# A five-stage tower kernel on one core: one pick comparison for four tiles, a rank mask made later, and another order of calls on five engines

### Which function is being tuned?

```python
h = embed[(prev * 263 + ids) % 262144] @ proj_w.T
x = layernorm(h)
ci = cumsum(x) / arange(1, 513)                    # running average, by head
dyn, gate = split(ci @ W_pe + b_pe)                # 16 heads, 31 taps each
w = softmax(stt_energy + sigmoid(gate) * dyn)      # over the taps
conv = sum_k w[..., k] * shifted(ci, 30 - k)
v = layernorm(conv @ W_fc.T + x) * gamma + beta
h = h + v
x = layernorm(h)
idx = top_k(x @ w_router, 128)                     # 128 rows of the sequence
sel = x[idx]                                       # sorted by score
a = sel + causal_attention(rmsnorm(sel, g1)) @ W_out.T
out = h + x.at[idx].set(a + gated_ffn(rmsnorm(a, g2)))
```

### What was edited?

There are four parts.

1. `select` makes `pick` for the four tiles with one `tensor_tensor` of 128x512 in place of four `tensor_scalar` of 128x128. `pick_r` goes up once a sequence instead of four times, and PE's `pick_rows` waits once ahead of its first tile instead of before each.
2. The mask's affine select moves out of the setup: POOL clears `over` ahead of the first gather, and builds the mask behind the second gather (`gather_next` of sequence 0). DVE's wait for it moves from the setup to the first `count_above`.
3. Each engine's `step` has its calls in another order.
4. The step labels are moved too, and with them where each engine's loop starts: SP begins a step with `load_rows` 0, POOL with `add_stt` 0 (so that its step t runs `rsqrt1` of sequence t-1), ACT with `cols_out` 3,1, and DVE with `rms1b`, which before came in the middle of a step that began with `att_max` 1. PE begins with `attend` 3 as before.

```diff
             def select(s):
...
-                for j in range(NT):
-                    V.tensor_scalar(pick[:, j, :], iota[:], rank[:, j:j + 1], None, ALU.is_equal)\
-                        .then_inc(pick_r, 1)
+                V.tensor_tensor(pick[:], iota[:].unsqueeze(1).to_broadcast([P, NT, CAP]),
+                                rank[:].unsqueeze(2).to_broadcast([P, NT, CAP]), ALU.is_equal).then_inc(pick_r, 1)
...
             def count_above(s, p, j):
 
                 if j == 0:
+                    if first_of(s):
+                        dve.wait_ge(oset, 2)
...
-                    if some(4 * s):
-                        dve.wait_ge(pick_r, 4 * s)
+                    if some(s):
+                        dve.wait_ge(pick_r, s)
...
+                pe.wait_ge(pick_r, s + 1)
                 for j in range(NT):
-                    pe.wait_ge(pick_r, 4 * s + j + 1)
                     m = T.matmul(bb[0][:, 0:D], pick[:, j, :], x2[p][:, j, :], start=(j == 0), stop=(j == NT - 1))
...
             def gather_next(s):
                 if not isinstance(s, int) or s + 1 < NSEQ:
                     gather(s + 1)
+                if first_of(s):
+                    gp.wait_ge(oset, 1)
+                    G.affine_select(out=over[:].rearrange("p j (t b) -> p j t b", b=NT),
...
+            G.memset(over[:], 0.0).then_inc(oset, 1)
             gather(0)
-            G.memset(over[:], 0.0).then_inc(oset, 1)
-            gp.wait_ge(oset, 1)
...
             take_index(0)
-            dve.wait_ge(oset, 2)
-
             dve.wait_ge(w_front, 16 * FRONT_LOADS)
...
                 if on[2]:
                     send_scores(s2, p2)
-                if on[4]:
-                    store(s4, p4, 1)
+                    load_scores(s2)
+                if on[0]:
+                    send_avg(s0)
+                    load_windows(s0)
+                    send_band(s0, 0)
```

More of the change, by code:

```diff
@@ L566, in step @@
                 p0, p1, p2, p3, p4 = p, 1 - p, p, 1 - p, p
+                if on[2]:
+                    add_stt(s2, 0)
+                    sub_max(s2, 0)
+                if on[4]:
+                    rms(s4, 0)
+                if on[2]:
+                    add_stt(s2, 1)
+                    normalise(s2, 0)
+                    sub_max(s2, 1)
+                if on[4]:
+                    mask_keys(s4, 0)
+                if on[3]:
+                    rsqrt2(s3)
+                if on[4]:
+                    norm_att(s4, 0)
+                if on[2]:
+                    normalise(s2, 1)
+                    add_beta(s2, p2, 1)
+                if on[4]:
+                    mask_keys(s4, 1)
+                if on[3]:
+                    rsqrt3(s3)
                 if on[1]:
-                    gather_next(s1)
+                    rsqrt1(s1)
                 if on[4]:
-                    rms(s4, 1)
+                    norm_att(s4, 1)
+                    norm_att(s4, 2)
+                    norm_att(s4, 3)
                 if on[1]:
-                    add_stt(s1, 0)
+                    add_beta(s1, p1, 0)
                 if on[3]:
@@ L575, in step @@
                 if on[1]:
[L576 to L580, removed]
+                    gather_next(s1)
                 if on[3]:
                     add_base(s3, p3, 1)
[L583 to L606, removed]
+                if on[4]:
+                    rms(s4, 1)
             G.memset(half_neg[:], -0.5).then_inc(pset, 1)
@@ L775, in step @@
                 if on[3]:
+                    qk_out(s3)
+                if on[4]:
+                    tanh2(s4, 2)
+                if on[3]:
                     att_exp(s3, 0)
[L777 to L780, removed]
                 if on[0]:
@@ L1118, in step @@
                     score(s2, p2, 0)
-                    norm3(s2, p2, 1)
                 if on[3]:
-                    att_rec(s3, 3)
+                    att_max(s3, 3)
                 if on[4]:
@@ L1124, in step @@
                 if on[2]:
+                    norm3(s2, p2, 1)
                     score(s2, p2, 1)
+                if on[3]:
+                    att_rec(s3, 2)
+                    att_rec(s3, 3)
                 if on[0]:
                     average(s0)
-                if on[3]:
-                    rms2(s3)
-                    rms2b(s3)
                 if on[2]:
@@ L1468, in step @@
                 if on[2]:
-                    band_t(s2, 1)
-                if on[4]:
-                    att_t(s4, 2)
+                    band_t(s2, 2)
                 if on[1]:
@@ L1475, in step @@
                     convolve(s2, 0)
-                    band_t(s2, 2)
+                    band_t(s2, 3)
+                if on[4]:
+                    att_t(s4, 2)
+                if on[2]:
+                    band_t(s2, 4)
                 if on[4]:
                     att_t(s4, 3)
-                    values(s4)
-                if on[2]:
-                    band_t(s2, 3)
-                if on[4]:
-                    w_out(s4)
                 if on[1]:
@@ L1486, in step @@
                 if on[2]:
+                    band_t(s2, 5)
+                if on[4]:
+                    values(s4)
+                if on[2]:
                     convolve(s2, 1)
-                    band_t(s2, 4)
-                if on[4]:
-                    turn(s4, 1)
                 if on[1]:
                     position(s1, 0)
+                if on[4]:
+                    w_out(s4)
                 if on[2]:
-                    band_t(s2, 5)
-                if on[4]:
-                    up(s4, 0)
+                    band_t(s2, 6)
                 if on[1]:
@@ L1500, in step @@
                     convolve(s2, 2)
[L1501 to L1504 removed]
                     band_t(s2, 7)
[L1506 to L1507 removed]
                 if on[1]:
                     position(s1, 2)
+                if on[4]:
+                    turn(s4, 1)
                 if on[2]:
```

223 lines of the change are left out of this document (112 added, 111 removed).

### What did one profiled run look like?

How to read it: one execution, slowest core, us unless ns; L and a number is a source line. 1 busy time by engine, 2 the same in 40 slices (tenths; PEclk the granted TensorE clock), 3 DMA queues, 4 the chain that set the end, 5 groups by cost and what they waited for, 6 DMA issues and landing times. The chain is left out here.

```text
span 1021.7 us, 24268 instructions
## 1 busy us (share of the span) xinstructions
PE 831.1 (81%) x8769; PEld 629.4 (62%) x8769; DVE 673.3 (66%) x1830; ACT 427.3 (42%) x1186; POOL 518.6 (51%) x446
## 2 busy tenths in 40 slices
PE   0447578999999998989797989979899999878675
PEld 0326455777777677667575767757577776666544
DVE  3333768686868687857677667867668787746421
ACT  0123244555555445543444436344454545433230
POOL 6153637565656564727455444756457473714120
PEclk9958799999999999989798998989899999989787
DMA  5245727272737364644427255462536463630000
GB/s 161 80 112 133 186 64 207 45 204 64 200 70 190 81 176 95 173 99 110 123 63 193 54 125 146 102 146 63 152 81 178 92 169 91 163 77 11 22 21 21
DMA packets 90273, 116.05 MB, mean 114 GB/s; under 512 B 9792, under 2 KB 69802, under 8 KB 90154
## 3 DMA queue, kind: packets, MB, share of 16 engines
q1 hardware_dynamic: 88106, 110.25, 41.6%
q0 software_dynamic: 2048, 4.20, 3.1%
HBM read 63.50 MB, written 50.92 MB: 112 GB/s over the span
## 5 line engine op out<-in xcount | busy, mean ns | idle before, releaser
L734 ACT ACTIVATE at<-bb,amax 128x128 f32<-128x128 f32 x256 | 90.4, 365 | 140.2 <-DVE amax L1041 140.2
L497 POOL TENSOR_TENSOR en<-en,stt_b 128x992 f32<-128x992 f32 x32 | 73.1, 2285 | 149.6 <-DVE en L915 149.6
L549 POOL TENSOR_TENSOR at<-at,arec 128x512 f32<-128x512 f32 x64 | 66.6, 1041 | 126.3 <-DVE arec L1046 126.3
L1439 PE MATMUL fb<-h_t,w 128*128 128x128 f32 x768 | 100.2, 287 | 4.3 <-DVE g_t L1072 2.8
L1311 PE MATMUL tb<-eye,rows 128*128 128x128 f32 x512 | 89.4, 301 | 16.8 <-DMA rows<-band_scratch 11.1
L1439 PEld LDWEIGHTS fb<-h_t,w 128*128 128x128 f32 x768 | 96.7, 203 | 6.7 <-DVE g_t L1072 3.2
L639 ACT ACTIVATE cols<-tb 128x512 f32<-128x512 f32 x128 | 76.5, 598 | 51.6 <-PE tb L1311 51.3
L915 DVE SCALAR_TENSOR_TENSOR en<-th,xb 128x496 f32<-128x496 f32 x64 | 42.9, 670 | 79.1 <-ACT th L669 79.1
L1311 PEld LDWEIGHTS tb<-eye,rows 128*128 128x128 f32 x512 | 60.8, 150 | 44.2 <-issue 14.4
L514 POOL TENSOR_TENSOR taps<-en,recs 128x496 f32<-128x496 f32 x64 | 64.1, 1025 | 45.6 <-DVE recs L931 45.6
L1325 PEld LDWEIGHTS cb<-cols,win 128*32 128x32 f32 x4096 | 70.9, 160 | 19.1 <-issue 16.9
(11 more groups left out here) (148 smaller groups left out, 1854.3 us busy)
## 6 DMA issues: line engine op xcount, KB each, us to landing
band_scratch<-taps SPq DMA_DIRECT2D x32, 1025.0 KB, 5.8
rows<-band_scratch SPq DMA_DIRECT2D x128, 256.0 KB, 4.5
win<-avg_scratch SPq DMA_DIRECT2D x32, 512.0 KB, 6.6
avg_scratch<-avg_n SPq DMA_DIRECT2D x32, 256.0 KB, 2.8
out<-base SPq DMA_DIRECT2D x32, 256.0 KB
sc_row<-score_scratch SPq DMA_DIRECT2D x16, 256.0 KB, 3.6
w<-in_w_t SPq DMA_DIRECT2D x2, 682.0 KB
emb<-in_embed,idx_now POOLq DMA_INDIRECT x64
```

The costliest lines, as they stand in the source:

```text
L497: G.tensor_tensor(en[:, 2 * b:2 * b + 2, :], en[:, 2 * b:2 * b + 2, :], stt_b[:].unsqueeze(1).to_broadcast([P, 2, H * K]), ALU.add).then_i ...
L549: G.tensor_tensor(at[:, g % 2, :, :], at[:, g % 2, :, :], arec[:, 4 * g:4 * g + 4].unsqueeze(2).to_broadcast([P, 4, P]), ALU.mult)\
L734: A.activation(at[:, g % 2, c, :], bb[0][:, c * P:(c + 1) * P], ACT.Exp, bias=amax[:, 4 * g + c:4 * g + c + 1], accum_out=asum[:, 4 * g + ...
L1439: m = T.matmul(fb[:, (w * FR + c) * P:(w * FR + c + 1) * P], (w1, w2)[w][:, k, f * P:(f + 1) * P], h2_t[:, k, :], start=(k == 0), stop=(k ...
```

### How long did it take before?

| | |
|---|---|
| median of 3 runs | 1025.18 us (1021.21 to 1026.15) |
| profiled execution, own time | 1023.53 us |
| its span, first to last instruction | 1021.7 us |
| busy: PE, DVE, POOL, ACT | 81%, 66%, 51%, 42% of the span |
| mean granted TensorE clock | 0.926 of full speed |

### What was expected?

The prediction took a step to be bounded by 48.8 of PE work plus three waits. Its terms, 8.7 + 29 + 3 + 2 + 2 = 44.7 off the profiled 1023.5, gave 979, stated as 980 for the median, range 962 to 1005.

### What happened to the run time?

Change in run time: -5.6%.

The changed kernel takes 968.19 us (median of 6 runs, 963.24 to 975.03), the kernel before 1025.66 in the runs beside it (1021.21 to 1031.94): a ratio of 0.944, 95% interval 0.940 to 0.948. The forecast of 980 was 12 too high, and the time lies inside the range. The profiled execution took 963.24 with a span of 961.4, so 60.3 less span than before.

What follows compares the result with a forecast made beforehand.

Steps and rivals of the forecast that it cites:

- The start: DVE's setup no longer waits for the mask; PE's first call comes 8.7 earlier (bounds 6.0 and 10.6).
- The pick: One comparison at 0.75 in place of four at 3.96; PE's wait of 2.02 at `pick_rows` goes to about nothing.
- The sum to the ready pick: On DVE, from the second product's end through `rms2b`, held count, product, two counts and comparison: 6.6.
- the order gives the pick's gain back: Rival: small waits of 0.7 more each keep a full step at 51.8; 1012; chance 0.17 shared with the comparison held.
- The full step: A step on PE falls from 51.8 to 49.7, a gain of 2.1, over about 14 steps: 29.
- the named risk: Sign of a wrong prediction: POOL, with `gather` between `add_base` 0 and 1, makes `rms` 1 late for `turn` 1; no size.
- the 2.3 of the rival: Rival, the band is late: `band_t` waits 2.3 a step for `rows`; 1036; chance 0.07 with any other slowing wait.
- The loop: At the loop's return, DVE's stop costs PE as much as before; a small gain of 2 over three rounds.
- with half of DVE's stop: Rival case at the loop's return: half of DVE's stop remains, 965; no chance given for this case alone.
- The dips of the clock: Idle at the pick lowered PE's clock in some loop steps; gain of 3 in all (bounds 0 and 6).
- The ramp down: In the last steps' single chain the pick occurs once or twice, 3.2 less each; gain taken as 2.
- the comparison wasn't held: Rival: POOL holds the comparison, 3.0 in place of 0.75; 1003; chance 0.17 shared with the gain given back.

Runs made afterwards that it cites:

- i_rms: The changed kernel with POOL's `rms` 1 ahead of `add_base` 1 instead of behind it: 963.72 us, ratio 0.940.
- d_flat: The kernel before with all twenty steps written out, so that no engine loops: 983.0 us, ratio 0.957.
- h_flat: The changed kernel with all twenty steps written out, so that no engine loops: 945.6 us, ratio 0.922.
- e_turn: The kernel before with only DVE's step labels moved, its loop beginning with `rms1b`, same order of calls: 1004.4 us, ratio 0.980.
- c_pad2: The kernel before with twelve small memsets in DVE's setup, so DVE's loop begins twelve instructions later: 1003.81 us, ratio 0.978.

### Why was the prediction right or wrong?

*The start* was right: 8.7 forecast, 8.6 measured, PE's first call at 20.58, and the select behind gather 1 cost nothing that shows by `embt` 3.

*The pick.* It was right that it leaves the path, and that the comparison isn't held: 0.69 in all sixteen. It was right in eight sequences on what is held in its place, `count_above` 1, for 2.78 where I wrote "up to 3.0"; in five it was `rms2b`, for which the sum had 0.35. The sum to the ready pick, 6.6, adds that 0.35 to a hold within which `rms2b` runs, so it is 0.35 too long. In a step with the count held the pick was ready 5.8 after `position` 2 started and PE came at 6.7, where I had 6.3 and 6.25: a margin of 0.9, not none. The 3.4 in the step shown is PE's own delay, 1.81 of idle and 1.69 of a longer `w_fc` 0. The 3.96 of four comparisons was two holds by POOL, 2.32 and 1.33, not a price of the form. The new order avoids them by place, and the comparison avoids them by starting first. What I didn't ask is what each of the two does alone: "the order gives the pick's gain back" was a rival, that the order makes nearly the same gain by itself wasn't.

*The full step*, 2.1 a step over 14 steps, 29. In the kernel as it is, written-out steps 3 to 8 gained 0.4 each. The waits on the pick and on `norm_att` went, but the named risk came true, and I hadn't put it into the sum: `turn` 1 waited for `rms2b`, 5.7 in these five steps, with a lower clock behind it in the step shown. `i_rms` shows what that was worth there, 1.6 a step. The waits on `rows` are about 1 a step (4.8 in 5) where I put 0.3, far from the 2.3 of the rival. Written out throughout (`d_flat` against `h_flat`), the steps from sequence 3 to 15 gained 1.7 each, 20.2 in twelve, the start 8.9, and the ramp up 8.8. For the ramp up, 8.1 in the kernel as it is, the sum had no term at all: all kernels in the new order have it (122.1 to 124.0), and the old order with the mask and the comparison took 128.9 to 130.5. That 37.4 is near my 8.7 + 29 is luck: a term that was missing made up for steps that gained less.

*The loop* was the step that failed: "I take the stop as equal, with a small gain of 2". DVE's stop went from 7.72 to 2.49, its cost to PE from 6.48 to 0.71, and the term is about 20 by `d_flat` and `h_flat`, and 21 by `e_turn`, which moved the labels alone. With 20 in place of 2 the sum gives 962, nearer to 968 than the forecast. The rival "with half of DVE's stop" gave 965 and was nearest of all. I held the equality because the loop had as many instructions; by `c_pad2`, with the same loop begun twelve instructions later, what counts is where they begin.

*The dips of the clock* (3) can't be told from the loop's term: both lie in steps 8 to 14. *The ramp down* (2) gained 0.2: with the comparison alone it fell by 4.4, from 191.5 to 187.1, and the new order took that back. Of the other rivals, the comparison wasn't held in any of sixteen, and the band wasn't late enough. The time lies in the range, 12 below the forecast, by a loop term 18 too small and a missing ramp up, against full steps and a ramp down that gained less.

### What carries over to other kernels?

Look at what two engines do to each other before blaming an instruction: a small operation with a median of 0.28 and a maximum of 2.33 is being held, and moving it past the other engine's call, or starting it first, frees it in any form. Look then at what has come into its place: here `rms2b` or a count was held instead. Before an order of calls is compared in a loop, move the loop's start by a few instructions, or write it out: twelve memsets were worth 22 here, more than the new order. Two edits that remove the same wait are worth one of them, so each is to be timed without the other. How much of this order's loss and gain is its own, and how much the place of its loop, needs both orders with their loops in a good place, which wasn't run.

### What was new of the hardware?

The race between two engines for who starts first tips on hundredths of a us. `rms2b` took 2.36 to 2.42 when it started 0.01 to 0.07 after `add_stt`, and 0.35 when it started 0.09 to 0.17 ahead of it; in the changed kernel it was held five times of sixteen, and in `h_flat`, with the same order of calls, twelve times. It reads one tensor and a scalar for each row, so a second full input isn't needed to be held. The addition of `rms2` shows a hold that the start alone doesn't explain: it was held by `add_base` 1 in five sequences in which it had started up to 0.45 ahead.
